# A two-layer scan and FFN network: whole-position scans for the first image's layer 1, layer 0 norms computed in one early block, a later wait for the last chunk, and another step for delta

**Profile.** How to read it: one execution, slowest core, us unless ns; L and a number is a source line. 1 busy time by engine, 2 the same in 40 slices (tenths; PEclk the granted TensorE clock), 3 DMA queues, 4 the chain that set the end, 5 groups by cost and what they waited for, 6 DMA issues and landing times. The chain is left out here.

```text
span 6234.3 us, 68415 instructions
## 1 busy us (share of the span) xinstructions
PE 4887.2 (78%) x20704; PEld 3415.4 (55%) x20704; DVE 4834.7 (78%) x5344; ACT 3398.2 (55%) x5222; POOL 4083.9 (66%) x3001
## 2 busy tenths in 40 slices
PE   6777776668888877777888877776888887777999
PEld 2222244446666646545666645563666664565777
DVE  7999769848888758956988866994888885796544
ACT  4433434337777646635777754662777764564222
POOL 6999538828888618835888843890888881785211
PEclk8898875589999988887999988888999998888999
DMA  5555224327776506625776723651676760562110
GB/s 196 213 210 208 79 104 165 118 105 238 244 249 242 183 29 224 212 76 183 243 257 229 260 98 119 212 178 55 240 259 231 262 211 24 200 214 97 54 46 33
DMA packets 339330, 1059.64 MB, mean 170 GB/s; under 512 B 31330, under 2 KB 121442, under 8 KB 333832
## 3 DMA queue, kind: packets, MB, share of 16 engines
q1 hardware_dynamic: 338952, 1055.17, 48.7%
HBM read 1046.13 MB, written 8.91 MB: 169 GB/s over the span
## 5 line engine op out<-in xcount | busy, mean ns | idle before, releaser
L851 PE MATMUL banks<-ident,prod 128*128 128x128 f32 x5280 | 938.0, 309 | 675.1 <-DVE prod L1072 479.9
L851 PEld LDWEIGHTS banks<-ident,prod 128*128 128x128 f32 x5280 | 683.5, 156 | 1014.0 <-DVE prod L1072 812.4
L1013 POOL TENSOR_TENSOR h<-half_du_a,Bb 128x512 f32<-128x512 f32 x768 | 965.5, 1276 | 65.1 <-DMA Bb<-half_rows 38.4
L949 ACT ACTIVATE banks<-half_delta_a,A 128x512 f32<-128x512 f32 x1152 | 770.4, 686 | 432.9 <-DVE half_delta_a L1040 203.8
L1059 DVE TENSOR_TENSOR_SCAN banks<-banks,h 128x512 f32<-128x512 f32 x660 | 807.5, 1223 | 163.9 <-ACT banks L949 92.8
L1072 DVE TENSOR_TENSOR prod<-banks,half_C_a 128x512 f32<-128x512 f32 x792 | 547.7, 692 | 112.5 <-DMA half_C_a<-half_rows 17.2
L1022 POOL TENSOR_TENSOR h<-h,half_C_a 128x512 f32<-128x512 f32 x360 | 462.3, 1284 | 259.2 <-DVE half_carry_a L1064 188.5
L885 PE MATMUL banks<-Cb,w_a 128*128 128x256 f32 x2304 | 552.4, 380 | 2.3 <-ACT Cb L962 2.3
L1059 DVE TENSOR_TENSOR_SCAN banks<-banks,half_carry_a,h 128x512 f32<-128x512 f32 x396 | 506.1, 1278 | 52.6 <-ACT banks L949 38.3
L872 PE MATMUL banks<-big,w_a 128*128 128x256 f32 x1728 | 469.2, 417 | 85.3 <-ACT Cb L962 83.3
L403 PE MATMUL banks<-prod,ident 128*128 128x512 f32 x648 | 384.5, 735 | 186.3 <-DVE prod L545 141.0
(11 more groups left out here) (328 smaller groups left out, 10830.8 us busy)
## 6 DMA issues: line engine op xcount, KB each, us to landing
Bb<-half_rows SPq DMA_DIRECT2D x640, 512.0 KB, 4.2
Cb<-half_rows SPq DMA_DIRECT2D x320, 512.0 KB, 4.5
w_a<-w_in SPq DMA_DIRECT2D x256, 576.0 KB, 5.6
half_C_a<-half_rows SPq DMA_DIRECT2D x160, 512.0 KB, 7.4
w_b<-w_in SPq DMA_DIRECT2D x128, 576.0 KB, 5.7
Bb<-rows SPq DMA_DIRECT2D x96, 512.0 KB, 4.1
Cb<-rows SPq DMA_DIRECT2D x96, 512.0 KB, 3.8
half_C_b<-half_rows SPq DMA_DIRECT2D x80, 512.0 KB, 7.4
```

The source lines that it names most:

```text
L851: mm = eng.matmul(ps[:, 0, at], src[:, at], m.ident[:, :], start=n == 0 and k == 0, stop=added(s) == (i + 1) * N, is_transpose=True, skip_ ...
L949: eng.activation(slot(s), m.delta[:, i % 2, :], ACT.Exp, scale=x.A(j, n)).then_inc(st.decay, 1)
L1013: eng.tensor_tensor(m.dBu[:, s % DRIVES, :], m.du[:, i % 2, :], m.B[b % BRING][:, cols(s % 2)], ALU.mult).then_inc(st.dbu, 1)
```

**Starting point.**

| | before |
|---|---|
| time, median of 3 runs | 6223.79 us (6221.63 to 6228.53) |
| the profiled execution's own time | 6236.14 us |
| its span in the trace | 6234.3 us |
| PE busy | 4887.2 us (78%) |
| DVE busy | 4834.7 us (78%) |
| POOL busy | 4083.9 us (66%) |
| ACT busy | 3398.2 us (55%) |
| mean granted TensorE clock | 0.876 |

**Reference program.**

```python
# x: (4, 384, 32, 32), that is 4 images of 384 channels and L = 1024 positions
x = x + L0_conv(ln_c(x))     # 4 directions of a selective scan, 16 states, 384 channels each,
                             # summed, layer norm with weights, gelu
x = x + L0_ffn(ln_t(x))      # 384 -> 1536 -> 384, both weights are Kronecker products
x = x + L1_conv(ln_c(x))     # in_proj 384 -> 2*768, causal conv of 4 taps, silu, one selective scan of
                             # 768 channels and 16 states, times silu(z), out_proj, layer norm
x = x + L1_ffn(ln_t(x))      # mixture of 4 experts, top 2, 384 -> 1536 -> 384
# a selective scan, for every channel and each state n, along the positions l:
#   delta = softplus(...);  h[l] = exp(delta[l]*A[n])*h[l-1] + delta[l]*u[l]*B[n,l];  y[l] += h[l]*C[n,l]
```

**Modification.** Four things change.

- Layer 1 of the first image has no guest work. It now runs `lane_scans` over whole positions (6 lanes of 16 steps of 1024 positions) in place of `fused_scans` (12 lanes of 16 steps of 512).
- The layer 0 norms of images 1 to 3 are computed in one new block, `norms_ahead`, right after the first image's norm, and stored in DRAM (`normed`). The norm of `ys` into `u` in `to_scans` is gone, and with it the load of the next image during layer 1's last norm; `out_projection` loads the finished norm into `u` instead.
- The last exchange of a layer 0 stage no longer holds that stage's end: the next norm block waits for the store and loads the chunk while it computes, and the add to `x` waits for it (`ready`). The store of layer 1's chunk is awaited in `out_projection`.
- In `fused_scans` the delta of the next lane is computed at step 4 instead of 10 (with the TensorE product four steps ahead of it and ScalarE's and VectorE's part one step behind it), except ahead of a lane that starts a new group, where it stays at 10. The ring's order follows.

```diff
@@ layer_norm(..., residual=None, ready=None)
                 eng.wait_ge(st.scaled, (c + 1) * CT)
+                if ready is not None:
+                    eng.wait_ge(*ready)
                 eng.tensor_tensor(m.x[:, :, cols(c)], m.x[:, :, cols(c)], dst[:, :, cols(c)],
                                   ALU.add).then_inc(st.added, 1)
+def norms_ahead(p, m, st, images, tiles, normed, sq, rstd, eps):
+    nc, ps = p.nc, m.ps
+    HALVES = len(images) * NH
+    def half(j):
+        return tiles[j // NH], cols(j % NH)
+    with nc.Block() as block:
+        @block.sync
+        def _(eng):
+            p.clear_last(eng, st)
+            for i, x in enumerate(images):
+                eng.dma_start(tiles[i], x).then_inc(st.loaded[i], 16)
+            for i in range(len(images)):
+                eng.wait_ge(st.normed, (i + 1) * NH)
+                eng.dma_start(normed[i], tiles[i]).then_inc(st.stored, 16)
+            eng.wait_ge(st.stored, 16 * len(images))
+        @block.tensor
+        def _(eng):
+            for j in range(HALVES + 1):
+                if j < HALVES:
+                    t, at = half(j)
+                    eng.wait_ge(st.loaded[j // NH], 16)
+                    if j >= 4:
+                        eng.wait_ge(st.centred, (j - 3) * CT)
+                    for k in range(CT):
+                        mm = eng.matmul(ps[:, j % 4, :], m.mean_mat[:, :], t[:, k, at], start=k == 0, stop=k == CT - 1)
+                    mm.then_inc(st.mean, 1)
+                if j:
+                    v = j - 1
+                    if v >= 4:
+                        eng.wait_ge(st.logged, v - 3)
+                    for k in range(CT):
+                        eng.wait_ge(st.squared, v * CT + k + 1)
+                        mm = eng.matmul(ps[:, 4 + v % 4, :], m.mean_mat[:, :], sq[:, k, cols(v % 2)], start=k == 0,
+                                        stop=k == CT - 1)
+                    mm.then_inc(st.variance, 1)
+        @block.vector
+        def _(eng):
+            for j in range(HALVES + 1):
+                if j < HALVES:
+                    t, at = half(j)
+                    eng.wait_ge(st.mean, j + 1)
+                    for k in range(CT):
+                        eng.tensor_tensor(t[:, k, at], t[:, k, at], ps[:, j % 4, :], ALU.subtract).then_inc(st.centred, 1)
+                if j:
+                    t, at = half(j - 1)
+                    eng.wait_ge(st.rstd, j)
+                    eng.tensor_tensor(t[:, :, at], t[:, :, at], over_tiles(rstd[:, cols((j - 1) % 2)]),
+                                      ALU.mult).then_inc(st.normed, 1)
+        @block.scalar
+        def _(eng):
+            eng.preload_act_table_set(EXP_LN)
...
@@ fused_scans(p, m, g, st, moved, directions, ...)
-    COPY_AT, BACK_AT, TAKE_AT, SUM_AT, DELTA_AT = 3, 4, 7, 8, 10
+    COPY_AT, BACK_AT, TAKE_AT, SUM_AT = 3, 4, 7, 8
     def delta_at(i):
-        return i * N + DELTA_AT
+        return i * N + (10 if fresh(i + 1) else 4)
...
                 here, there = guests[q]
                 eng.wait_ge(st.accumulated, (q + 1) * E)
-                eng.dma_start(out[:, :, there], g.x[:, :, here]).then_inc(st.sent, 16)
-                eng.wait_ge(st.sent, 16 * (q + 1))
-                if following is not None:
-                    eng.dma_start(m.x[:, :, there], following[:, :, there]).then_inc(st.reloaded, 16)
+                eng.dma_start(out[:, :, there], g.x[:, :, here]).then_inc(moved.sent, 16)
+                if following is not None and q < len(guests) - 1:
+                    eng.wait_ge(moved.sent, 16 * (q + 1))
+                    eng.dma_start(m.x[:, :, there], following[:, :, there]).then_inc(moved.reloaded, 16)
...
-            if following is not None:
-                eng.wait_ge(st.reloaded, 16 * (L // QUARTER))
@@ out_projection(p, m, st, w_out, y, z, out, sent=None, following=None, u=None)
         def _(eng):
             p.clear_last(eng, st)
+            if following is not None:
+                eng.wait_ge(st.gated, CT)
+                eng.dma_start(u, following).then_inc(st.fetched, 16)
+                eng.wait_ge(st.fetched, 16)
+            if sent is not None:
+                eng.wait_ge(sent, 16)
@@ build: first_image, after its layer_norm
+                norms_ahead(p, m, s_ahead, [io["x"][i] for i in range(1, B)], [m.h[:, :, :], ys, un], [normed[i] for i in range(1, B)],
+                            m.prod, rstd, m.eps6)
@@ build: from_scans(name, late=None, before=None, x=None, following=None)
-                layer_norm(p, m, s_norm[0], ys, ys, m.prod, rstd, m.eps5, residual=(ACT.Gelu, "ln_w", "ln_b"))
+                rest = slice(L - 2 * QUARTER, L - QUARTER)
+                def last_chunk(eng):
+                    eng.wait_ge(s_moved.sent, 16 * (L // QUARTER - 1))
+                    eng.dma_start(m.x[:, :, rest], x[:, :, rest]).then_inc(s_moved.reloaded, 16)
+                layer_norm(p, m, s_norm[0], ys, ys, m.prod, rstd, m.eps5, residual=(ACT.Gelu, "ln_w", "ln_b"),
+                           fetch=None if x is None else last_chunk,
+                           ready=None if x is None else (s_moved.reloaded, 16 * (L // QUARTER)))
...
+            def whole_scans(name, following):
+                with ExitStack() as scans:
+                    ms = scan_tensors(scans, name + "_1")
...
+                    mamba = [Named(kts=[xin[:, t, :] for t in range(DT1)], wx=lambda t: m.w1x[:, t, :], rank=R1,
+                                   turned=False)]
+                    lanes = [Named(direction=0, u=xin[:, t, :], A=m.A1, a_at=(t // CT) * N * CT + t % CT,
+                                   dt_at=K0 * C + t * P, reverse=False, take=take_tile(t), after=0) for t in range(DT1)]
+                    lane_scans(p, ms, s_scan, mamba, lanes, rows,
+                               load_ahead=lambda eng, done: eng.dma_start(w_out, p.io["w_out"]).then_inc(done, 16))
+                    out_projection(p, m, s_out, w_out, xin, z, m.h, following=following, u=u)
...
-                layer_norm(p, m, s_norm[0], m.h, m.h, m.prod, rstd, m.eps5, residual=(None, "gamma", "beta"),
-                           fetch=None if following is None else next_image)
+                layer_norm(p, m, s_norm[0], m.h, m.h, m.prod, rstd, m.eps5, residual=(None, "gamma", "beta"))
@@ build: to_scans
                 layer_norm(p, m, s_norm[1], m.x, un, m.prod, rstd, m.eps5)
-                layer_norm(p, m, s_norm[0], ys, u, m.prod, rstd, m.eps6)
```

More of the change, by code:

```diff
@@ L162, in layer_norm @@
 def layer_norm(p, m, st, src, dst, sq, rstd, eps, loaded=None, fetch=None, aside=None, after=None,
-               residual=None):
+               residual=None, ready=None):
     nc, ps = p.nc, m.ps
@@ L249, in _ @@
                                        scale=m.vec[:, w:w + 1]).then_inc(st.scaled, 1)
+def norms_ahead(p, m, st, images, tiles, normed, sq, rstd, eps):
[49 more added lines that the diff above has]
+            eng.preload_act_table_set(EXP_LN)
+            for j in range(HALVES + 1):
+                if j < HALVES:
+                    t, at = half(j)
+                    if j >= 2:
+                        eng.wait_ge(st.variance, j - 1)
+                    for k in range(CT):
+                        eng.wait_ge(st.centred, j * CT + k + 1)
+                        eng.activation(sq[:, k, cols(j % 2)], t[:, k, at], ACT.Square).then_inc(st.squared, 1)
+                if j:
+                    v = j - 1
+                    if v >= 2:
+                        eng.wait_ge(st.normed, v - 1)
+                    r = rstd[:, cols(v % 2)]
+                    eng.wait_ge(st.variance, v + 1)
+                    eng.activation(r, ps[:, 4 + v % 4, :], ACT.Ln, bias=eps[:, :]).then_inc(st.logged, 1)
+                    eng.wait_ge(st.logged, v + 1)
+                    eng.activation(r, r, ACT.Exp, scale=-0.5).then_inc(st.rstd, 1)
@@ L563, in _, with fused_scans @@
             take(len(lanes) - 1)
-def fused_scans(p, m, g, st, directions, tiles, rows, guests, pattern, out, following=None, turn=None, load_ahead=None):
+def fused_scans(p, m, g, st, moved, directions, tiles, rows, guests, pattern, out, following=None, turn=None, load_ahead=None):
     nc, ps, low = p.nc, m.ps, m.low
@@ L783, in _ @@
                     at = slice(there, there + QUARTER)
-                    eng.dma_start(m.x[:, :, at], following[:, :, at]).then_inc(st.reloaded, 16)
+                    eng.dma_start(m.x[:, :, at], following[:, :, at]).then_inc(moved.reloaded, 16)
             if load_ahead is not None:
@@ L1407, in _, with out_projection @@
                 eng.activation(xin[:, t, :], acc[:, t % 3, :], ACT.Silu).then_inc(st.silu_x, 1)
-def out_projection(p, m, st, w_out, y, z, out):
+def out_projection(p, m, st, w_out, y, z, out, sent=None, following=None, u=None):
     nc, ps = p.nc, m.ps
@@ L1751, in _, with build @@
                     down(*divmod(u, UNITS))
-def build(nc, io, out, rows, half_rows):
+def build(nc, io, out, rows, half_rows, normed):
```

(63 more changed lines are left out.)

**Estimate beforehand.** Scan stages fill most of the span, where VectorE issues almost without a gap and waits for ScalarE's decays. Savings of 80 + 28 - 10 + 28 = 126 us gave 6098 us, range 6050 to 6150.

**After the run.** Change in run time: -1.6%.

| | before | after |
|---|---|---|
| median | 6225.11 us (6221.63 to 6228.53, 4 runs) | 6127.8 us (6117.61 to 6129.51, 4 runs) |
| ratio, 95% interval | | 0.984 (0.9823 to 0.9857) |
| span of the profiled execution | 6234.3 us | 6127.5 us |
| VectorE busy within that span | 4834.7 us | 4820.2 us |

A forecast was written before the change was run, and what follows sets the result against it.

The forecast's parts named there:

- main cause: Layer 0 scan stages: VectorE waits for ScalarE's late decay, 1.70 us before step 14 in a second-half lane.
- last chunk's exchange: Ends of scan stages: 19 us saved after three layer 0 stages, 9 at three layer 1 ends, net 28.
- next squeeze: Layer 0 lanes, gelu pair at step 8: with delta six steps earlier it just fits, by the durations.
- Delta step: Scan stages, delta six steps earlier: 103 us from two layer 0 lanes in three, taken as 80 saved.
- The price of a first-half lane: Layer 0 first-half lanes: 92.8 us lost to ScalarE over 36 lanes, 2.6 each; 24 such lanes change.
- 23 us set aside for all that reappears: Off the 103 us of layer 0 lanes, leaving 80: waits that reappear elsewhere, some of it in layer 1.
- First image's layer 1 over whole positions: Scans and weighings of that stage: 30 us saved, 6 more by carry copies and takes, 8 given back; net 28.
- Norms in one early block: Layer 0 norms: three of 14.0 us go, 42 saved; the new block costs 52; net 10 lost.

**Why the prediction held, and where its terms were off.**

The prediction was 6098 us in a range of 6050 to 6150; the kernel took 6127.8 us. It put the saving at 126 us and it was 97. The main cause was named rightly, and its size was put too high, as was that of the last chunk's exchange.

**Main cause: ScalarE was late with one decay in each layer 0 lane, and the early delta ended that in two lanes of three, which gave 52 of the 97 us.** Timeline of ScalarE in the kernel before, around the one gap of 1.70 us that VectorE had in such a lane (start, duration, engine, line, output and input, in brackets the idle time before and what ended it):

```profile
2109.00 0.63 ACT L937 ACTIVATE half_du_a<-half_du_a 128x512 f32<-128x512 f32 x1
2110.30 0.69 ACT L949 ACTIVATE banks<-half_delta_a,A 128x512 f32<-128x512 f32 x1 [0.67 <-DVE prod L1072]
2114.96 0.69 ACT L949 ACTIVATE banks<-half_delta_a,A 128x512 f32<-128x512 f32 x1 [3.97 <-DVE half_delta_a L1040]
2115.67 1.28 ACT L962 ACT_TABLE_LOAD   x1
2116.97 0.84 ACT L962 ACTIVATE Cb<-banks,vec 128x256 f32<-128x256 f32 x2
2117.82 1.28 ACT L993 ACT_TABLE_LOAD   x1
2119.12 2.52 ACT L949 ACTIVATE banks<-half_delta_a,A 128x512 f32<-128x512 f32 x4
```

ScalarE stood idle for 3.97 us, until VectorE had read delta's bank, because the decay of step 13 takes that bank over. Only then came the table load, two gelus and the load back, 3.4 us, and then the decay of step 14, for which VectorE had waited. The same place in the changed kernel:

```profile
2087.78 1.30 ACT L1029 ACTIVATE banks<-half_delta_a,A 128x512 f32<-128x512 f32 x2 [2.71 <-DVE half_delta_a L1120]
2089.10 1.28 ACT L1042 ACT_TABLE_LOAD   x1
2090.40 0.84 ACT L1042 ACTIVATE Cb<-banks,vec 128x256 f32<-128x256 f32 x2
2091.25 1.28 ACT L1073 ACT_TABLE_LOAD   x1
2092.55 2.53 ACT L1029 ACTIVATE banks<-half_delta_a,A 128x512 f32<-128x512 f32 x4
2096.80 0.69 ACT L1029 ACTIVATE banks<-half_delta_a,A 128x512 f32<-128x512 f32 x1 [1.73 <-DVE prod L1152]
2097.51 1.28 ACT L1042 ACT_TABLE_LOAD   x1
```

The wait for delta's bank (2.71 us) is still there, now ahead of the gelu pair of step 8, but two decays run between it and the gelus, not one. The decay behind the pair, at 2092.55, is done by 2093.2. VectorE wants it at 2094.66, for it has scans and weighings to do meanwhile, the last lane's sum to add into the result, and in this lane the experts' partial sums to take from PSUM (1.2 us); in a lane without these it would want the decay some 0.2 us after it is done. The second pair starts at 2097.51, 6 us before VectorE's step 14. The prediction called the gelu pair of step 8 the next squeeze and said that it just fits; it did: the scans' waits at steps 8 and 9 came to 0.8 us a layer 0 stage at most. That order, and not ScalarE's load, was the reason is shown by the kernel before with nothing but that gelu pair one step earlier, in front of the blocked decay: 6106.85 us, ratio 0.9803 (0.9787 to 0.982), 21 us under the whole change. VectorE's waits at step 14, 41.3 us a stage, were gone there.

A table load took 1283 ns in these traces. The Trainium skill, page "ScalarE: Activation LUTs", section "What ACT_TABLE_LOAD costs", gives the same 1283 ns and adds a drain of about 1380 ns to each switch. This case shows no such drain: the decay before the load ends at 2115.65, the load runs from 2115.67 to 2116.95 and the first gelu starts at 2116.97, and likewise on the way back. So the detour costs 3.4 us. By that page of the Trainium skill, which sums load and drain to 2.66 us, an estimate for it is 2 x 2.66 + 0.84 = 6.2 us. The measurement decides.

**Delta step: 80 us forecast net, 52 to 60 measured; this term was mis-sized.** Two parts.

- The price of a first-half lane. The prediction divided 92.8 us, all that the group waited for ScalarE, by 36 lanes: 2.6 us. But that sum holds more than step 14: 27.0 us of it stand at step 6 of layer 0 and 9.7 at step 6 of layer 1. And it leaves out 17.0 us at step 14 that the trace puts to GpSimd, though moving the gelus alone removed them. At step 14 VectorE waited 22.6 us in the 12 first-half lanes of a stage, 1.88 each (and 1.70 in a second-half lane, as forecast). After the change 12.6 us of 41.3 were left, exactly those of the unchanged lanes. So 24 x 1.70 + 24 x 1.88 = 86 us was on offer at step 14, not 103. The waits at step 6 fell too, from 36.9 to 19.8 us in the three stages, of which the prediction says nothing; that 86 and 17 make up its 103 is luck. Some 27 us came back elsewhere in layer 0 (9.5 at step 0, 6.2 at step 15, the rest spread): 76 us gained.
- Layer 1. It has no gelu pair near step 13, so it had nothing to gain, and it lost 16 us in three stages. The allowance for this was inside the 23 us set aside for all that reappears, which was too little: 27 us in layer 0 and 16 in layer 1 came back. With delta early in layer 0 alone the layer 1 stages went back from 390.7, 390.5 and 387.0 us to 384.6, 384.5 and 383.6, and the kernel took 6108.26 us, 19.5 less. Of the 18 us that layer 1's scans lost, 5.9 are waits for TensorE's turned-back sum and 6.0 are waits for GpSimd at step 15; the cause behind the latter was not isolated.

With delta back at step 10 everywhere the kernel took 6179.91 us, 52 more than with the change; by the scan stages of those two traces it is 57 (75.8 in layer 0 less 18.4 in layer 1), and by those of the kernels before and after 60.

**First image's layer 1 over whole positions: 28 us forecast, 28.3 measured.** By VectorE's timelines the scans took 326.9 us in place of 364.9, and 9.6 came back at the start, where one delta and one drive of 1024 positions stand before the first scan. No run took this part back alone, but in every kernel that has these scans in the one form or the other they take the same time to 0.4 us.

**Norms in one early block: 10 us lost by the forecast, 10 by the measurement.** Without the block, and the norms back in each image, the kernel took 6117.71 us. VectorE's timeline of the block in the changed kernel, and behind it TensorE's first products of the first scan stage in that kernel and in the one before, tell why six half norms cost 52 us:

```profile
40.68 1.88 DVE L302 TENSOR_TENSOR h<-h,banks 128x512 f32<-128x512 f32 x3 [12.43 <-PE banks L283]
...
59.85 1.88 DVE L302 TENSOR_TENSOR big<-big,banks 128x512 f32<-128x512 f32 x3
...
65.34 1.88 DVE L302 TENSOR_TENSOR big<-big,banks 128x512 f32<-128x512 f32 x3
...
71.18 1.76 DVE L306 TENSOR_TENSOR big<-big,Cb 128x1536 f32<-128x1536 f32 x1 [0.27 <-ACT Cb L328]
92.70 1.23 DVE L603 SCALAR_TENSOR_TENSOR delta_first<-banks,du_first 128x1024 f32<-128x1024 f32 x1 [19.76 <-ACT du_first L528]
```

```profile
78.45 8.32 PE L456 MATMUL banks<-big,w0x 128*44 128x512 f32 x12 [8.75 <-PEq L263]
```

```profile
30.02 5.32 PE L377 MATMUL banks<-big,w0x 128*44 128x512 f32 x12 [3.50 <-PEq L171]
```

12.4 us pass before the first centring, while the image is loaded; the halves then follow each other every 5.5 us (59.85 to 65.34) and are through at 72.9; and 19.8 us pass until the first delta, 8.2 more than the 11.6 before the change. Some 5 of the 8.2 are the last store, with which alone the block ends: it was issued at 73.0 us and took 5.0 to land. The other 3 are TensorE's: having stood idle for 8.75 us, it took 8.32 us for the twelve products at a granted clock of 0.64, most of the way down from the upper of its two levels (2.4 GHz) to the lower (1.2 GHz); before the change the same twelve took 5.32 us at 1.00. 12.4 + 32.3 + 8.2 = 52.9. The norms themselves are cheaper than three separate ones of 14 us; it is the first load, hidden under other work before, and the last store, new with the change, that stand in the open, and a TensorE slowed down behind them.

**The last chunk's exchange: 28 us forecast, 21 measured.** After a layer 0 stage the next norm came 7.02, 7.01 and 6.77 us behind the last addition instead of 11.86, 12.00 and 12.09: 15 us, where 19 were forecast on the assumption that the gap would shrink to the 5.39 us ahead of an ordinary norm. TensorE's first product of that norm, before and after:

```profile
2169.00 6.87 PE L190 MATMUL banks<-big,mean_mat 128*128 128x512 f32 x12 [9.82 <-PEq L717]
```

```profile
2147.12 8.30 PE L190 MATMUL banks<-big,mean_mat 128*128 128x512 f32 x12 [3.83 <-PEq L799]
```

It starts 6.0 us sooner behind the stage's last product. But these products ran at a granted clock of 0.65, where it was 0.78 before, and VectorE's first centring followed 5.50 us after their start instead of 4.34, so 1.2 us went back. At the three layer 1 ends 10.5 us became 4.4: 6 us, where 9 were forecast from no row that showed this gap. No run took this part back alone either; both figures are the timelines'.

The sum by the measured terms is 60 + 28 - 10 + 21 = 99 us, or 91 with the 52 us by which the medians differ in the delta's place, and 97 were measured.

**What to carry to other kernels.**

Where an engine's list of instructions has one that must wait for a buffer and a long detour (here two table loads around gelus) close behind it, try the detour in front of the wait: a step's shift of two gelus was worth 121 us, more than the 52 of the rearranged ring. Read the price of a stall from the step at which it stands, not from a group's total wait divided by its lanes. And before work that is hidden is collected into a block of its own, price the load ahead of it and the store behind it: here they ate the saving of three norms and 10 us more.

**What the runs showed that was not expected.**

A change that only helps layer 0 (delta at step 4) costs layer 1's scans 7.5, 7.4 and 3.3 us in the three stages, and only in the first half of the positions, where ScalarE and VectorE also keep the carries; whether that is why was not shown. The second half was the same to 0.3 us. And the old kernel with a single number changed, the step of one gelu pair, took 6106.85 us against 6127.8 for the whole change; only the changed kernel with delta early in layer 0 alone came as low, at 6108.26. The moved gelus together with the whole-position scans and the later exchange were not run; if the terms add up, 6106.85 - 28 - 21 gives an estimate of 6058 us.
